# Attention on eight cores: projections, logarithms and key squares placed at other steps of a head

**Profile.** One profiled execution on the slowest core, in us unless ns is written; L12 is line 12 of the kernel. 1 busy time (PEld: TensorE's weight loads), 2 busy tenths in 40 slices (PEclk: granted clock), 3 DMA queues, 4 the chain that ended last, 5 costly groups with the idle time before them and its releaser, 6 DMA issues.

```text
span 3321.3 us, 59155 instructions; the slowest of 8 cores (3318.0 to 3321.3 us)
## 1 busy us (share of the span) xinstructions
PE 3209.2 (97%) x20889; PEld 1544.9 (47%) x20889; DVE 1688.2 (51%) x2260; ACT 1643.6 (49%) x2004; POOL 135.1 (4%) x183
## 2 busy tenths in 40 slices
PE   5999999999999999999999999999999999999999
PEld 4888644444444444444444444444444433444444
DVE  1444712147667666766766676667667773000000
ACT  0111100067777777777777777777777772000000
POOL 1000000000000000000000000000000000000000
PEclk9999999999999999999999999999999999999999
DMA  9966063311221220220221212202202246576651
GB/s 155 168 108 104 7 97 75 53 20 24 23 23 16 31 23 12 27 31 12 23 28 19 23 15 31 23 12 28 29 12 23 34 106 149 121 143 140 149 133 58
DMA packets 166762, 191.98 MB, mean 58 GB/s; under 512 B 107728, under 2 KB 130512, under 8 KB 159568
## 3 DMA queue, kind: packets, MB, share of 16 engines
q0 software_dynamic: 131760, 130.17, 28.4%
q1 hardware_dynamic: 34720, 58.02, 5.8%
HBM read 285.29 MB, written 24.64 MB: 93 GB/s over the span
## 4 chain that ended last, share of the span: by engine, by line
PE 87%; ACT 5%; DVE 3%; issue 3%; DMA 1%; POOL 0%; another core or an unknown queue 0%; ACTq 0%; DVEq 0%; POOLq 0%
PE sps L1054 13%; PE sps L871 12%; PE avps L899 11%; PE fps L809 8%; PE sps L882 7%; PE fps L932 7%; PE fps L975 6%; PE fps L943 5%; ACT PT L736 4%; PE sps L752 4%; PE sps L751 3%; PE sps L1062 3%; PE fps L956 3%; PE fps L753 2%; DVE acc L533 1%
## 5 line engine op out<-in xcount | busy, mean ns | idle before, releaser
L533 DVE TENSOR_TENSOR acc<-acc,PT 128x1024 f32<-128x1024 f32 x896 | 1096.8, 1224 | 447.8 <-ACT PT L736 430.6
L736 ACT ACTIVATE PT<-sps,grow 128x1024 bf16<-128x1024 f32 x1024 | 1101.8, 1110 | 397.9 <-PE sps L882 357.1
L871 PE MATMUL sps<-qnopeT,knopeT 128*128 128x512 bf16 x2048 | 555.9, 378 | 68.3 <-ACT PT L736 62.3
L899 PE MATMUL avps<-PT,V1h 128*128 128x512 bf16 x2048 | 604.0, 378 | 0.3 <-ACT PT L736 0.3
L871 PEld LDWEIGHTS sps<-qnopeT,knopeT 128*128 128x128 bf16 x2048 | 180.2, 97 | 364.8 <-issue 203.3
L751 PE MATMUL sps<-w_kva_bf,X 128*128 128x290 bf16 x1024 | 296.0, 289 | 33.7 <-DMA X<-xb 27.9
L975 PEld LDWEIGHTS fps<-wkvb,k_cnT 128*128 128x128 bf16 x4096 | 250.4, 98 | 165.3 <-issue 105.9
L975 PE MATMUL fps<-wkvb,k_cnT 128*128 128x128 bf16 x4096 | 313.4, 220 | 0.6 <-ACT V1h L726 0.6
L882 PE MATMUL sps<-qropeM,ropeP 64*128 64x512 bf16 x2048 | 310.0, 381 | 0.0
L752 PE MATMUL sps<-w_kva_bf,X 128*128 128x290 bf16 x1024 | 298.5, 291 | 0.0
L629 DVE TENSOR_TENSOR stage<-sps,xres 128x512 f32<-128x512 f32 x64 | 44.3, 692 | 498.3 <-PE sps L1062 276.6
(11 more groups left out here) (134 smaller groups left out, 2447.6 us busy)
## 6 DMA issues: line engine op xcount, KB each, us to landing
X<-xb POOLq DMA_DIRECT2D x15, 2048.0 KB, 24.6
wo<-w_o POOLq DMA_DIRECT2D x7, 4096.0 KB, 30.6
wcol<-wcols POOLq DMA_DIRECT2D x20, 1024.0 KB, 9.0
xres<-x SPq DMA_DIRECT2D x64, 256.0 KB, 3.8
out<-stage SPq DMA_DIRECT2D x64, 256.0 KB, 3.1
wqn<-w_qb POOLq DMA_DIRECT2D x32, 384.0 KB, 9.1
wkvb<-w_kvb POOLq DMA_DIRECT2D x32, 256.0 KB, 7.6
qropeM<-qrot SPq DMA_DIRECT2D x64, 128.0 KB, 2.3
```

What stands on the lines that cost most here:

```text
L533: e.tensor_tensor(a[:], a[:], PT[g % 4][:], ALU.add).then_inc(v_add, 1)
L736: e.activation(PT[g % 4][:], s_ps[g % 2][:], AF.Exp, scale=SCALE, bias=grow[:, h % 2:h % 2 + 1]).then_inc(s_exp, 1)
L871: e.matmul(s_ps[gg % 2][:, v * 512:v * 512 + 512], knopeT[h % 2][:, k:k + 128], qnopeT[h % 2][:, q], start=True, stop=False)
L899: i = e.matmul(av_ps[qc][:], V1h[h % 2][:, k:k + 128], PT[g % 4][:, u * 512:u * 512 + 512], start=(p == 0 and u == 0), stop=(p == 15 and u ...
```

**Timings so far.**

| what | value |
|---|---|
| three runs, us | 3882.66, 3672.39, 3836.09 (median 3836.09) |
| profiled execution: its own time, us | 3322.95 |
| its span on the slowest core, us | 3321.3 |
| span of the cores, us | 3318.0 to 3321.3 |
| mean granted TensorE clock of the cores in it | 0.997 to 0.998 |
| PE busy | 3209.2 us, 97% |
| ACT busy | 1643.6 us, 49% |
| DVE busy | 1688.2 us, 51% |
| chain that ended last | PE 87%, ACT 5%, DVE 3%, issue 3%, DMA 1% |

**Computes.**

```python
xn = layernorm(x)
q_c = rmsnorm(xn @ w_qa); q_nope, q_rope = split(q_c @ w_qb)
k_c, k_rope = split(xn @ w_kva); k_nope, v = split(rmsnorm(k_c) @ w_kvb)
query = concat(q_nope, rope(q_rope)); key = concat(k_nope, rope(k_rope))
attn = softmax(query @ key.T * 192 ** -0.5)
out = x + (attn @ v) @ w_o + xn @ (U * S @ V.T).T
```

**Change tried.** For odd t the query projection (line 943) is spread over steps 8 to 15, three matmuls a step, where it had six a step in steps 8 to 11; VectorE's scaling and ScalarE's square of the query follow later. The row sums' logarithm stays at steps 2 and 18 of ScalarE, the exponential behind it goes to steps 4 and 20, and VectorE's use of it to steps 5 and 21. The four key squares go from steps 6, 8, 10, 12 to 8, 10, 12, 14; their sums on TensorE come two at a time in steps 9, 11, 13, 15, where there was one a step in 8 to 15. The small matmuls of steps 20 to 28 go one step later.

```diff
--- before.py
+++ after.py
@@ -551,13 +551,14 @@
             for h in range(-1, NH):
                 t = h + 1
                 for i in range(NST):
-                    if i == 3 and h >= 1:
+                    if i == 5 and h >= 1:
                         head_out(2 * h - 1)
-                    if i == 19 and h >= 0:
+                    if i == 21 and h >= 0:
                         head_out(2 * h)
                     if t < NH:
-                        if i == 10 or i == 12:
-                            n = (i - 10) // 2
+
+                        if i in ((10, 12), (12, 16))[t % 2]:
+                            n = (i - 10) // 2 if t % 2 == 0 else (i - 12) // 4
                             c = slice(n * 512, n * 512 + 512)
                             e.wait_ge(t_qn, t * 2 + n + 1)
                             e.tensor_tensor(qnopeT[t % 2][:, c], f_ps[n][:], rstdB[:, c], ALU.mult
@@ -672,12 +673,15 @@
                 e.activation(rstdB[:, c], ssq_ps[:, c], AF.Sqrt, scale=1.0 / QR).then_inc(s_rt, 1)
 
 
-            def recip(f):
+            def log_sums(f):
 
                 e.wait_ge(t_l, f + 1)
                 if f >= 1:
                     e.wait_ge(s_rl, f)
                 e.activation(lnl[:], f_ps[f % 2 == 0][:], AF.Ln).then_inc(s_ln, 1)
+
+            def recip(f):
+
                 e.wait_ge(s_ln, f + 1)
                 if f >= 1:
                     e.wait_ge(v_o, f)
@@ -690,8 +694,12 @@
                         e.wait_ge(t_v, h * 8 + 8)
                         e.activation(V1h[h % 2][:, 7 * 512:], f_ps[1][:], AF.Identity).then_inc(s_v, 1)
                     if i == 2 and h >= 1:
+                        log_sums(2 * h - 1)
+                    if i == 4 and h >= 1:
                         recip(2 * h - 1)
                     if i == 18 and h >= 0:
+                        log_sums(2 * h)
+                    if i == 20 and h >= 0:
                         recip(2 * h)
                     if t < NH:
                         if 1 <= i <= 8:
@@ -701,14 +709,14 @@
                                 e.wait_ge(t_s, h * NST)
                             e.activation(knopeT[t % 2][:, n * 512:(n + 1) * 512], f_ps[n % 2][:], AF.Identity
                                          ).then_inc(s_k, 1)
-                        if i in (6, 8, 10, 12):
-                            j = (i - 6) // 2
+                        if i in (8, 10, 12, 14):
+                            j = (i - 8) // 2
                             e.wait_ge(s_k, t * 8 + 2 * j + 2)
                             if 4 * t + j >= 2:
                                 e.wait_ge(t_ks, (4 * t + j - 1) * 2)
                             e.activation(sq[j % 2][:], knopeT[t % 2][:, j * 1024:(j + 1) * 1024], AF.Square
                                          ).then_inc(s_ksq, 1)
-                        if i == 13:
+                        if i == 13 + 4 * (t % 2):
                             e.wait_ge(v_qn, t * 2 + 2)
                             if t >= 1:
                                 e.wait_ge(t_qq, t * 2)
@@ -735,6 +743,7 @@
                             e.wait_ge(v_row, h + 1)
                         e.activation(PT[g % 4][:], s_ps[g % 2][:], AF.Exp, scale=SCALE,
                                      bias=grow[:, h % 2:h % 2 + 1]).then_inc(s_exp, 1)
+            log_sums(2 * NH - 1)
             recip(2 * NH - 1)
 
 
@@ -933,31 +942,31 @@
                                              k_cnT[:, c * TB + i * 512:c * TB + i * 512 + 512],
                                              start=(c == 0), stop=(c == KVC - 1))
                             m.then_inc(t_k, 1)
-                        elif i < 12:
-                            n, half = (i - 8) // 2, i % 2
+                        elif i < (12, 16)[t % 2]:
+                            per = (6, 3)[t % 2]
+                            n, c0 = (i - 8) * per // QRC, (i - 8) * per % QRC
                             if i == 8:
                                 e.wait_ge(d_wqn[w], 16 * (t // 2 + 1))
-                            if half == 0:
+                            if c0 == 0:
                                 e.wait_ge(s_k, t * 8 + 7 + n)
-                            for c in range(6 * half, 6 * half + 6):
+                            for c in range(c0, c0 + per):
                                 m = e.matmul(f_ps[n][:], wqn[w][:, c * ND:c * ND + ND],
                                              q_cnT[:, c * TO + n * 512:c * TO + n * 512 + 512],
                                              start=(c == 0), stop=(c == QRC - 1))
-                            if half == 1:
+                            if c == QRC - 1:
                                 m.then_inc(t_qn, 1)
                         elif i < 16:
                             n, half = (i - 12) // 2, i % 2
-                            if t % 2 == 0:
-                                if i == 12:
-                                    e.wait_ge(d_wqr[t // 2 % 2], 32 * (t // 4 + 1))
-                                if half == 0:
-                                    e.wait_ge(v_qn, t * 2 + n + 1)
-                                for c in range(6 * half, 6 * half + 6):
-                                    m = e.matmul(f_ps[n][:], wqr[t // 2 % 2][:, c * 128:c * 128 + 128],
-                                                 q_cnT[:, c * TO + n * 512:c * TO + n * 512 + 512],
-                                                 start=(c == 0), stop=(c == QRC - 1))
-                                if half == 1:
-                                    m.then_inc(t_qr, 1)
+                            if i == 12:
+                                e.wait_ge(d_wqr[t // 2 % 2], 32 * (t // 4 + 1))
+                            if half == 0:
+                                e.wait_ge(v_qn, t * 2 + n + 1)
+                            for c in range(6 * half, 6 * half + 6):
+                                m = e.matmul(f_ps[n][:], wqr[t // 2 % 2][:, c * 128:c * 128 + 128],
+                                             q_cnT[:, c * TO + n * 512:c * TO + n * 512 + 512],
+                                             start=(c == 0), stop=(c == QRC - 1))
+                            if half == 1:
+                                m.then_inc(t_qr, 1)
                         else:
                             n, half = (i - 16) // 2, i % 2
                             if half == 0:
@@ -979,8 +988,8 @@
                                                  skip_group_check=True)
                             if half == 1:
                                 m.then_inc(t_v, 1)
-                        if 8 <= i <= 15:
-                            n = i - 8
+                        for n in ((i - 9, i - 8) if i in (9, 11, 13, 15) else ()):
+
                             e.wait_ge(s_ksq, t * 4 + n // 2 + 1)
                             if n == 0 and h >= 1:
                                 e.wait_ge(v_o, 2 * h)
@@ -990,8 +999,8 @@
                                              sq[n // 2 % 2][:, (n % 2) * 512 + k * 128:(n % 2) * 512 + k * 128 + 128],
                                              ones_bf[:, 0:1], start=True, stop=True, skip_group_check=True)
                             m.then_inc(t_ks, 1)
-                        if t % 2 == 0 and (i == 20 or i == 22):
-                            n = (i - 20) // 2
+                        if t % 2 == 0 and (i == 21 or i == 23):
+                            n = (i - 21) // 2
                             e.wait_ge(v_qr, t + n + 1)
                             if n == 0 and h >= 0:
                                 e.wait_ge(v_o, 2 * h + 1)
@@ -999,7 +1008,7 @@
                                 e.wait_ge(v_pm, t + 1)
                             e.matmul(av_ps[0][:], perm2_bf[:], qr[:, n * 512:n * 512 + 512], start=True, stop=True,
                                      skip_group_check=True).then_inc(t_pm, 1)
-                        if i == 24:
+                        if i == 25:
                             e.wait_ge(v_kd, t + 1)
                             if t % 2 == 0:
                                 e.wait_ge(v_pm, t + 2)
@@ -1007,8 +1016,8 @@
                                 e.wait_ge(v_o, 2 * h + 1)
                             e.matmul(av_ps[0][:, 0:128], ones_bf[:], kdiag[:], start=True, stop=True,
                                      skip_group_check=True).then_inc(t_kb, 1)
-                        if i == 26 or i == 28:
-                            n = (i - 26) // 2
+                        if i == 27 or i == 29:
+                            n = (i - 27) // 2
                             c = slice(n * 512, n * 512 + 512)
                             if n == 0:
                                 e.wait_ge(s_qsn, t + 1)
@@ -1028,6 +1037,8 @@
                     if i == 17 and h >= 0:
                         if t < NH and t % 2 == 0:
                             e.wait_ge(v_qr, t + 2)
+                        elif t < NH:
+                            e.wait_ge(v_qn, t * 2 + 2)
                         sum_rows(2 * h)
```

**Outcome.** The kernel now needs 1.6% less time.

The kernel with the change takes 3413.62 us in the median of six runs (3268.09 to 3721.45), where six runs of the kernel before gave 3599.4 us (3322.38 to 3882.66). The ratio is 0.9837, with a 95% interval of 0.9822 to 0.9851: faster by 1.6%, and within 2%. The medians mix executions at different granted clocks, so the measure is the ratio, taken over the executions in which no die's clock fell (in the one of 3721.45 us the cores of one die had 0.847 to 0.854, and those of the other needed 3264.7 to 3266.8 us).

A forecast was written before the change was run, and what follows sets the result against it. TensorE was taken to bound the kernel, its 62.3 us of waits for exponentials the gain: 2 to 2.5 us in each of 16 pairs, 35 us likeliest. The three runs' median less 35 us gave 3800 us, range 3640 to 3890.

The forecast's parts named there:

- TensorE's wait for exponentials: Among the heads, where TensorE bounds the kernel, only its waits for the exponentials count: 62.3 us over all heads.
- the stall behind the square of the rope part: On the chain over ScalarE at 1707.92, this stall stays in the main; no size given.
- the base of the time: Whole kernel: the time is the median of three runs (3672 to 3883 us) less 35 us; the range is theirs.
- the size of the parting: At the step at 1672.45, parting logarithm and exponential takes away about 0.6 us.
- The projection's part: Odd heads, steps 12 to 15: twelve of 24 query matmuls moved there give TensorE some 2.6 us to do.
- some four: TensorE's waits for exponentials in a pair of heads: some four, about 0.6 us each, from 62 waits within 1500 us.
- The bound: Over all heads, TensorE's 62.3 us of waits for exponentials, 1.9% of the span, bounds the gain.
- The way to slower: Key sums one step behind their squares: 0.6 us lost at 128 squares, 77 us; ending at about 3880 us.

**Why the time fell by 1.6%, and where the prediction missed.**

**The main cause.** An iteration over a head has 32 steps, each with one tile of scores; times of a step here are those of a pair of steps, from its first score matmul to that of the next pair. An odd head is one that is projected without the rope part. TensorE bounds the stage of the heads, and it lost time where ScalarE, which must take the exponential of a tile before TensorE can write scores into its buffer again, had too much other work in a pair of steps. Two parts of the change take such places away, each on its own. With only the odd heads' query projection spread the kernel took 0.9925 of the time (0.9896 to 0.9955), and its steps became 31.8 us shorter; with only the logarithm and the exponential two steps apart it took 0.9934 (0.9910 to 0.9958), and 22.8 us went. Together that is 54.6 us; the whole change took 52.6 us from the same steps, the difference being steps 18 and 20 of odd heads: the parting alone took 0.06 us from step 18 and the projection alone 0.07 us from step 20, 16 times each, and the whole change did not get these a second time. The other 2 us of the span's 54.7 lie outside these heads. With the key squares alone the ratio was 1.0016 (0.9985 to 1.0047), and the steps grew by 1 us in all: no part of the gain.

**That the place was TensorE's wait for exponentials: right.** In steps 12 and 13 of an odd head ScalarE had two exponentials of the scores (2.12 us together), a square of keys (1.06 us) and one of the query (1.05 us), 4.2 us in all, while TensorE's pair took 2.82 us. The scores of the next pair then waited, in the kernel before; in the kernel after, the same pair has no idle time:

```profile
1634.22 0.59 PE L871 MATMUL sps<-qnopeT,knopeT 128*128 128x512 bf16 x2
1636.17 0.59 PE L871 MATMUL sps<-qnopeT,knopeT 128*128 128x512 bf16 x2 [1.36 <-ACT PT L736]
...
1639.56 0.59 PE L871 MATMUL sps<-qnopeT,knopeT 128*128 128x512 bf16 x2 [0.41 <-ACT PT L736]
```

```profile
1607.04 1.02 PE L880 MATMUL sps<-qnopeT,knopeT 128*128 128x512 bf16 x4
```

The prediction named the scores at 1639.56; the longer wait is the one at 1636.17. In odd heads the old steps 12 to 19 took 2.82 + 4.33 + 4.19 + 3.32 = 14.66 us; with twelve more matmuls in them they took 15.34 us, while steps 8 to 11, where the twelve came from, fell by 1.30 + 1.29 us. 2.59 us of matmuls cost 0.68 us in their new place; the other 1.91 us went into time that had been waiting. How much of this the later square of the query brings is open: it moved together with the projection in every run.

**That the stall behind the square of the rope part stays: right.** The chain of the kernel after, a pair of heads (start us, length us, what), shows that stall and the one behind the square of the query, now in step 17:

```profile
1613.48 1.05 ACT qsqn L723
1614.53 1.01 ACT PT L744
1615.68 0.59 PE sps L880 x2
...
1679.43 1.05 ACT qsqr L728
1680.48 1.01 ACT PT L744
1681.63 0.59 PE sps L880 x2
```

In even heads steps 16 and 18 took 3.49 and 4.11 us before and 3.48 and 4.11 after. The stall behind the square of an odd head's query moved and shrank: 1.36 and 0.41 us of idle time behind it before, 0.47 us at 1615.68 after, and step 18 of odd heads rose by 0.56 us.

**The steps that failed: the base of the time, and the size of the parting.** The step that put the time outside its range is the base: the prediction took the median of three executions, 3836.09 us, for the level of the kernel before, and their spread for the range; six executions have a median of 3599.4 us, and the profiled one took 3322.95 us. The other is a term of the sum: the prediction gave the parting of logarithm and exponential 0.6 us in a pair of heads, at the one place where the chain showed a logarithm, about 10 us in all, and 35 us (32 to 40) for the whole, where the span fell by 54.7 us. The kernel has two logarithms in every head, so four places in a pair, and each gave 0.26 to 0.44 us: 22.8 us. The projection's part was worth 31.8 us, somewhat above the 22 to 30 us that the forecast left for it. Its "some four" waits in a pair of heads are too few as well: 62 waits in 1500 us make over five in a pair, which takes 130.3 us. ScalarE's records around one such place, step 2 of an even head, before and then after (start us, length us, engine, line, what):

```profile
1672.45 0.60 ACT L680 ACTIVATE lnl<-fps 128x512 f32<-128x512 f32 x1 [0.62 <-PE fps L906]
...
1673.19 0.63 ACT L684 ACTIVATE rl<-lnl 128x512 f32<-128x512 f32 x1
...
1673.73 0.58 ACT L702 ACTIVATE knopeT<-fps 128x512 bf16<-128x512 f32 x1
...
1674.20 1.11 ACT L736 ACTIVATE PT<-sps,grow 128x1024 bf16<-128x1024 f32 x1
```

```profile
1644.51 0.60 ACT L681 ACTIVATE lnl<-fps 128x512 f32<-128x512 f32 x1 [0.62 <-PE fps L915]
...
1645.01 0.59 ACT L710 ACTIVATE knopeT<-fps 128x512 bf16<-128x512 f32 x1
...
1645.48 1.12 ACT L744 ACTIVATE PT<-sps,grow 128x1024 bf16<-128x1024 f32 x1
```

From the logarithm's start to that of the exponential of the scores it was 1.75 us; now it is 0.97. The scores behind it come 0.35 us earlier (step 4 of even heads), less than the 0.78 us; the rest had presumably been slack. Two steps later the second activation falls where ScalarE has room: steps 6 and 22 took the same time in both kernels. With only VectorE's use of the reciprocal moved, and the two activations left together, the span was 3320.9 us: no gain, so VectorE is not the cause, and the room on ScalarE is what is left.

**The bound was read from rows that undercount.** The prediction took 62.3 us of idle time as all that could be won. That the gain of 54.7 us stayed under it is luck, for it is no bound: this idle time fell by 22.3 us with the projection alone (62.3 to 40.0) and by 13.2 us with the parting alone (62.3 to 49.1), for 31.8 and 22.8 us of time. A place in the kernel before, TensorE's records (start, length, the idle time in brackets):

```profile
1675.52 0.59 PE L899 MATMUL avps<-PT,V1h 128*128 128x512 bf16 x2
1675.95 0.59 PE L871 MATMUL sps<-qnopeT,knopeT 128*128 128x512 bf16 x2
1676.95 0.59 PE L871 MATMUL sps<-qnopeT,knopeT 128*128 128x512 bf16 x2 [0.40 <-ACT PT L736]
```

Two matmuls without a wait start 0.43 us before the next (1675.52 to 1675.95). Here 1.00 us passes, so 0.57 us is lost, and the row says 0.40: the 0.59 us of length includes an end that the next matmul would have overlapped. A wait under some 0.16 us (0.59 - 0.43) shows as none. Counted in this way, from start to start, the waits ahead of the score matmuls of line 871, over all heads on one core, come to 107.8 us before and 54.3 us after, and to 74.7 us with the projection alone and 84.8 us with the parting alone; these fall by 53.5, 33.1 and 23.0 us, close to the 52.6, 31.8 and 22.8 us that the steps became shorter. The Trainium skill, Perfetto Trace Analysis, "Tensor Engine Instruction (MATMUL, LD_WEIGHTS)", says that the profile works out a matmul's end from the size of the instruction and a delay of the on-chip memory SBUF, and does not observe it. This trace is in line with that, by the 0.17 us between the two readings, but does not show it: an observed end that overlaps the next matmul would look the same.

**The way to slower: did not happen.** The key sums one step behind their squares were to make TensorE wait, 0.6 us each. Steps 8 to 15 of even heads took 5.16 us a pair of steps before and after, to 0.00 us. With the key squares and sums alone the steps grew by 1 us in all and the median was 0.55 us from that of the kernel before, though the interval of the ratio would still hold a loss of 0.5%.

**The time itself.** 3800 us, between 3640 and 3890, stood on the level of the three runs then known. Three more runs of the same kernel gave 3323.16, 3526.41 and 3322.38 us, so three runs were too few to set the level. The profiled execution of 3322.95 us, with a granted clock of 0.997 to 0.998 on all cores, was the better base: less the forecast's 35 us it gives 3288 us, and the profiled execution after took 3268.14 us. The range held neither that nor the median of 3413.62 us.

**What to carry to other kernels.**

Where two engines alternate through two buffers, compare the work of each pair of steps, not that of the stage: half a projection moved into the steps in which TensorE had least to do cost a quarter of its time (0.68 of 2.59 us), and two 0.6 us activations in one step of ScalarE cost more than the same two in steps apart. Before sizing such a gain, count every place in the loop where the pattern stands, and measure the steps from start to start; the idle column of a pipelined engine leaves out part of each wait.

**What the runs showed of the hardware.**

Halving the number of groups of one-column matmuls lowered their busy time in the profile and saved no time. The sums of the key squares, before and then after (busy us, mean ns of one):

```profile
L989 PE MATMUL avps<-ones_bf,sq 128*128 128x1 bf16 x1024 | 62.1, 164 | 0.0
```

```profile
L998 PE MATMUL avps<-ones_bf,sq 128*128 128x1 bf16 x1024 | 43.8, 164 | 0.0
```

18.3 us less, while the steps that hold them took the same time in even heads (4 x 5.16 us) and the kernel with that part alone gained nothing. The opposite is seen in the query projection, whose groups of six became groups of three in odd heads:

```profile
L943 PE MATMUL fps<-q_cnT,wqn 128*128 128x512 bf16 x768 | 187.0, 380 | 0.4 <-ACT knopeT L702 0.4
```

```profile
L953 PE MATMUL fps<-q_cnT,wqn 128*128 128x512 bf16 x768 | 197.7, 380 | 0.0
```

10.7 us more for the same 768 matmuls of the same 380 ns. Per group that is 18.3 / 128 = 0.14 us and 10.7 / 64 = 0.17 us, near the 0.16 us by which a matmul's recorded length reaches past the start of the next. So the likely reading is that each group counts one such end, and its busy time goes with the number of groups.
